# Three long VectorE instructions of a graph-attention kernel read one operand from PSUM instead of SBUF

## The edit

Keys plus edge projections are written back into the PSUM banks of the projections, after the values have been formed from them, and the product with the queries reads them there; the projection of the next group therefore waits for the product (`prod_ready`) and not for the values. The messages take the weights from bank `S` itself, so the next scores go into `S` after the messages (`msg_ready`). The row of numbers 0 to 127 is copied once into `S`, and the comparison of ranks reads it there; it moves ahead of `difference`, which waits for it.

```diff
             def scores_to_rows(g, b):
                 hold(eng, alpha_ready, HALVES * (g + 1), passed)
                 if seen(g):
-                    hold(eng, peaks_sb, g, passed)
+                    hold(eng, msg_ready, HALVES * g, passed)
...
                 if part == 0 and seen(n, 2):
-                    eng.wait_ge(ve_ready, n - 1)
+                    eng.wait_ge(prod_ready, n - 1)
...
             eng.wait_ge(rows_named, 2)
+            eng.tensor_copy(S[:, 3 * P:], row_no).then_inc(edge_made, 1)
+            eng.wait_ge(edge_made, 2)
+            prob_of = S[:, P:P + SG].rearrange("p (t h) -> p t h", t=G)
...
                 eng.wait_ge(e_ps, n + 1)
-                eng.tensor_tensor(kj[h], kv[b][:, half(h), 0:D], e4, ALU.add).then_inc(kj_ready, 1)
                 if seen(g, 2):
                     eng.wait_ge(msg_ready, n - 3)
                 eng.tensor_tensor(ve[b][:, half(h)], kv[b][:, half(h), D:], e4, ALU.add).then_inc(ve_ready, 1)
+                eng.wait_ge(ve_ready, n + 1)
+                eng.tensor_tensor(e4, kv[b][:, half(h), 0:D], e4, ALU.add).then_inc(kj_ready, 1)
 
             def product(g, b, h):
-                eng.wait_ge(kj_ready, HALVES * g + h + 1)
-                eng.tensor_tensor(kj[h], kj[h], q[b][:, half(h)], ALU.mult).then_inc(prod_ready, 1)
+                n = HALVES * g + h
+                eng.wait_ge(kj_ready, n + 1)
+                if seen(n, 2):
+                    eng.wait_ge(alpha_ready, n - 1)
+                eng.tensor_tensor(kj[h], E_ps[h].rearrange("p (t c) -> p t c", t=HT), q[b][:, half(h)], ALU.mult)\
+                   .then_inc(prod_ready, 1)
...
-                eng.tensor_tensor(same[b], row_no.rearrange("p (o n) -> p o n", o=1).to_broadcast([P, G, P]),
+                eng.tensor_tensor(same[b], S[:, 3 * P:].rearrange("p (o n) -> p o n", o=1).to_broadcast([P, G, P]),
                                   per_tile(rank_f, g, P), ALU.is_equal).then_inc(same_ready, 1)
...
             def difference(g):
                 eng.wait_ge(peak_ready, g + 1)
+                eng.wait_ge(same_ready, g + 1)
...
-                eng.tensor_copy(msg[b][:, :, D:MSG], S[:, P:P + SG].rearrange("p (t h) -> p t h", t=G))\
-                   .then_inc(weights_sb, 1)
+                eng.tensor_copy(msg[b][:, :, D:MSG], prob_of)
...
-                eng.wait_ge(weights_sb, g + 1)
 
             def messages(g, b, h):
                 eng.tensor_tensor(msg[b][:, half(h), 0:D].rearrange("p t (h c) -> p t h c", h=H),
                                   ve[b][:, half(h)].rearrange("p t (h c) -> p t h c", h=H),
-                                  per_head(msg[b][:, half(h), D:MSG], HT), ALU.mult).then_inc(msg_ready, 1)
+                                  per_head(prob_of[:, half(h)], HT), ALU.mult).then_inc(msg_ready, 1)
...
                 if exists(f):
+                    same_nodes(f, c)
                     difference(f)
                 mix_slot(mix, 2)
                 if exists(g):
                     neighbours(g, b, u)
-                if exists(f):
-                    same_nodes(f, c)
```

More of the change, by code:

```diff
@@ L580, in edges_and_mix @@
     peak_ready, diff_ready, prob_ready, back_ps = sem("peak_ready"), sem("diff_ready"), sem("prob_ready"), sem("back_ps")
-    weights_sb, peaks_sb, same_ready = sem("weights_sb"), sem("peaks_sb"), sem("same_ready")
+    peaks_sb, same_ready = sem("peaks_sb"), sem("same_ready")
     msg_ready, u_ps, u_sb = sem("msg_ready"), sem("u_ps"), sem("u_sb")
@@ L1123, in step @@
                     eng.tensor_tensor(hb, hb, b2, ALU.add).then_inc(edge_made, 1)
-                    eng.wait_ge(edge_made, 2)
+                    eng.wait_ge(edge_made, 3)
             for g in range(2):
```

## The program it belongs to

```python
kj = k[src] + e                                   # e = edge_attr @ We
alpha = jnp.einsum('ehc,ehc->eh', q[dst], kj) / jnp.sqrt(jnp.float32(C))
amax = jax.ops.segment_max(alpha, dst, num_segments=n)
ea = jnp.exp(alpha - amax[dst])
denom = jax.ops.segment_sum(ea, dst, num_segments=n)
alpha = ea / (denom[dst] + 1e-16)
msg = (v[src] + e) * alpha[:, :, None]
out = jax.ops.segment_sum(msg, dst, num_segments=n)
```

## Where the time went without the edit

| what | before |
|---|---|
| time, median of 3 (lowest to highest) | 3759.39 us (3752.52 to 3760.47) |
| profiled execution: time, span | 3769.34 us, 3767.6 us |
| busy: PE, VectorE (DVE), GpSimd (POOL), ScalarE (ACT) | 70%, 66%, 60%, 34% |
| L698 gathers of keys and values, whole run | x832, mean 1127 ns |
| L700 gathers of queries, whole run | x832, mean 1116 ns |
| L1022 keys times queries, L1077 messages times weights | x208 each, mean 1202 and 1206 ns |
| L1044 equal ranks, 1500 to 2500 us | x44, mean 1217 ns |
| L1015, L1018 (one operand in PSUM) | x208 each, mean 1215 and 1212 ns |
| VectorE L991 waiting for VectorE L989, 1500 to 2500 us | 6.7 us in 44 waits |
| DMA, mean over the span | 196 GB/s |

### One profiled run, no edit

How to read it: one execution, slowest core, us unless ns; L and a number is a source line. 1 busy time by engine, 2 the same in 40 slices (tenths; PEclk the granted TensorE clock), 3 DMA queues, 4 the chain that set the end, 5 groups by cost and what they waited for, 6 DMA issues and landing times. The chain is left out here.

```text
span 3767.6 us, 52077 instructions
## 1 busy us (share of the span) xinstructions
PE 2652.7 (70%) x12692; PEld 2115.5 (56%) x12693; DVE 2496.1 (66%) x5370; ACT 1279.3 (34%) x2908; POOL 2272.6 (60%) x2072
## 2 busy tenths in 40 slices
PE   6777567788787878788878788878751033099992
PEld 2333356666666666666666666666640023089992
DVE  5777567777777777777777777777754675134444
ACT  3444133343343334444443343334310011034441
POOL 1222477777777777777777777777751522723331
PEclk8999888899999999989998899999985555599996
DMA  6333677777788878788888788888761422522226
GB/s 182 109 109 109 204 218 244 241 247 245 243 254 250 259 243 250 245 246 255 260 254 250 245 249 251 259 249 253 241 196 30 149 66 70 164 74 72 70 71 221
DMA packets 391631, 738.91 MB, mean 196 GB/s; under 512 B 55215, under 2 KB 274011, under 8 KB 378156
## 3 DMA queue, kind: packets, MB, share of 16 engines
q1 hardware_dynamic: 249788, 353.91, 31.6%
q0 software_dynamic: 120928, 365.60, 30.1%
q10 hardware_dynamic: 20880, 19.01, 1.7%
HBM read 528.29 MB, written 211.02 MB: 196 GB/s over the span
## 5 line engine op out<-in xcount | busy, mean ns | idle before, releaser
L698 POOL DMA_INDIRECT arena<-kv_d,arena x832 | 937.6, 1127 | 254.4 <-issue 252.6
L700 POOL DMA_INDIRECT arena<-q_d,arena x832 | 928.6, 1116 | 253.6 <-issue 253.3
L777 PE MATMUL banks<-arena 128*128 128x256 f32 x3328 | 782.5, 383 | 30.6 <-DMA arena<-in_edge_cols 26.8
L777 PEld LDWEIGHTS banks<-arena 128*128 128x128 f32 x3328 | 624.4, 193 | 121.7 <-issue 16.3
L803 PE MATMUL banks<-arena 128*128 128x273 f32 x1664 | 522.6, 443 | 39.2 <-ACT arena L905 35.6
L803 PEld LDWEIGHTS banks<-arena 128*128 128x128 f32 x1664 | 305.9, 208 | 194.1 <-ACT arena L905 155.5
L905 ACT ACTIVATE arena<-banks 128x273 f32<-128x273 f32 x832 | 324.5, 400 | 188.9 <-PE banks L803 170.3
L1015 DVE TENSOR_TENSOR arena<-arena,banks 128x1024 f32<-128x1024 f32 x208 | 252.7, 1215 | 191.9 <-DMA arena<-q_d,arena 189.3
L361 PE MATMUL banks<-arena 128*128 128x512 f32 x588 | 270.6, 611 | 78.1 <-DVE arena L449 77.0
L790 PE MATMUL banks<-ident,arena 64*128 64x64 f32 x104 | 30.3, 291 | 394.4 <-ACT arena L896 394.4
L1499 POOL DMA_INDIRECT y_d<-arena x105 | 125.1, 1191 | 281.9 <-DVE arena L1810 207.7
(11 more groups left out here) (261 smaller groups left out, 4372.9 us busy)
## 6 DMA issues: line engine op xcount, KB each, us to landing
part_d<-arena SPq DMA_DIRECT2D x104, 1092.0 KB, 8.5
arena<-in_edge_cols SPq DMA_DIRECT2D x104, 1024.0 KB, 11.5
slot_d<-arena SPq DMA_DIRECT2D x105, 136.0 KB
arena<-slot_d SPq DMA_DIRECT2D x105, 136.0 KB, 2.1
arena<-kv_d,arena POOLq DMA_INDIRECT x832, 7.8
arena<-q_d,arena POOLq DMA_INDIRECT x832, 6.5
kv_d<-arena SPq DMA_DIRECT2D x49, 256.0 KB, 2.0
arena<-y_d SPq DMA_DIRECT2D x7, 1792.0 KB, 10.5
```

The costliest lines, as they stand in the source:

```text
L698: eng.indirect_dma_start(kv[b][:, t], None, kv_d, bass.IndirectOffsetOnAxis(src_c[b][:, t:t + 1].bitcast(I32), 0)).then_inc(done, 16)
L700: eng.indirect_dma_start(q[b][:, t], None, q_d, bass.IndirectOffsetOnAxis(dst_c[b][:, t:t + 1].bitcast(I32), 0)).then_inc(done, 16)
L777: mm = eng.matmul(E_ps[h][:, t * D:(t + 1) * D], ea[b][:, c, e:e + P], we[:, c], start=c == 0, stop=c == KD - 1)
```

## Timing with the edit

New time over old: 1.004, so close to no change.

The changed kernel takes 3774.6 us (median of 6, 3770.44 to 3779.0) against 3760.67 us before (median of 6): ratio 1.004, 95% interval 1.0027 to 1.0052. The forecast was 3770 us in a range of 3690 to 3815 us.

What follows compares the result with a forecast made beforehand. GpSimd's gathers were taken as the pace, with the VectorE, ScalarE and TensorE chain, some 43 us a pair, as second limit. -115 + 120 and a few us for PSUM's slower access gave 3770 us, range 3690 to 3815.

Steps and rivals of the forecast that it cites:

- a longer chain: VectorE's scores through exponential, TensorE and ScalarE back to VectorE: lengthened, with the other step, 2.3 us a pair, some 120 us.
- the comparison's price: Rank comparison ahead of the difference: 1.4 us of the chain, and the difference's wait once more in the other step.
- Gathers get cheaper: GpSimd in the edge stage: gathers come near 0.96 us, a group's 16 with gaps to about 20.5 us.
- What that is worth: VectorE's waits for gathers in the edge stage: 2.2 us a pair, at most about 115 us over 52 pairs.
- The self-waits: VectorE waiting on itself, keys for values: 0.23 us each, three times a pair, and the difference's wait once more.
- two ways to end faster: TensorE's shorter idle keeps its clock up, or a ScalarE table load hides the comparison: about 3690 us; chance of faster 0.36.

Runs made afterwards that it cites:

- keys undone: The changed kernel with keys times queries undone alone: keys go to SBUF ahead of the values, the product reads two SBUF operands; 3841.09 us, ratio 1.023.

## Review

### Why the forecast came out right

The forecast was a small loss: what VectorE no longer waits for gathers, 115 us, would be given back by a longer chain, 120 us. The kernel lost 14 us. The main cause is the second half of that sum: the comparison of ranks, moved ahead of the difference (scores less the largest of each destination), stands in the chain from VectorE's scores through ScalarE's exponential to TensorE, and costs some 120 us, while the rest of the change, cheaper gathers above all, gains 104. (A pair is two groups' steps, a long one and a short one, with one tile of the mixer.) With the comparison alone put back to its old place, and its operand in SBUF, the changed kernel took 3652.4 us instead of 3774.6, and the comparison moved alone in the kernel before, operands untouched, cost 0.63% (3779.4 against 3756.7 us). So the mechanism was the forecast one. That 3770 us came within 5 us is partly luck: the gain was put 24 us too low and the comparison's price some 35 us too low, and the two errors offset each other.

- Gathers get cheaper: right. The mean went from 1115 to 968 ns where 960 was expected, and GpSimd stopped being the pace (127.5 us of waits for VectorE in 1000 us, 0.3 before). A group's 16 gathers at 0.96 us and 0.30 us of issue come to 20.2 us, not the 20.5 of the forecast, on which nothing else of it rests. The Trainium skill's "SBUF — State Buffer", section "Who interferes with whom", states that a VectorE instruction with two SBUF inputs contends with GpSimd's reads and one with at most one, outside VectorE's 2-port modes (which that section says a `tensor_tensor`, as here, does not have), does not; the trace agrees, with 1.89 us for a gather under the comparison before and 0.96 us under the one after.
- What that is worth: put somewhat low. With the comparison put back, the rest of the change gained 104 us; the forecast's terms for that are 115 less some 35 for VectorE's waits on itself, 80 us. But it counted every pair alike. The steps without the mixer, in the last five of which VectorE had waited 29.5 us for gathers, gained 29 us; the pairs with it lost 33.
- The comparison's price was put too low: 1.4 us in one step of a pair and 0.23 in the other, 85 us in all. It costs some 120 us, 2.5 us a pair (46.3 against 43.8 us with the comparison put back). In the long step VectorE's part of the chain grew by 1.30 us, but only 0.82 us of it count against the kernel with the comparison put back: there the exponential starts when ScalarE's table load for it ends (1.28 us long), and in the changed kernel it waits 0.82 us longer for the difference. In the short step the forecast saw only a self-wait, because VectorE had no idle there; but the comparison used to stand between the difference and L966 and covered ScalarE's table load, the exponential, and the mixer's two activations for which L966 waits. Moved ahead, it leaves VectorE idle for 1.24 us a pair (27.2 us in 22). About 0.5 us more came from TensorE's clock (5.28 to 5.70 us and 9.67 to 9.74 us for what follows L790, where TensorE turns the weights). The three make 2.55 us.
- The self-waits were put too high: 0.23 us each was forecast, and the starts of the two sums moved apart by 0.12 us.
- The forecast named two ways to end faster. That the comparison hides behind a table load of ScalarE came true for about 0.5 us of its 1.30 us in the long step and not in the short one. That TensorE idles less ahead of the exponential's result and keeps its clock was half right. In the long step its idle ahead of L790 shrank from 5.8 to 3.6 us and what follows from 9.95 to 9.74 us. In the short step the idle grew from 1.7 to 2.8 us, and what follows from 5.02 to 5.70 us (all means of 49). Eight spare matmuls in that idle brought the changed kernel to 3689.7 us, so the clock is worth some 85 us here; but the kernel before lost to it too, and the change moved the balance by only 0.47 us a pair, some 23 us.

Why the comparison had to move can be read from the change: it now reads bank S, into which TensorE turns the weights. The Trainium skill's "PSUM — Partial Sum Buffer", section "PSUM bank collisions raise a hardware error", asks that engines be ordered by bank and group of 32 partitions (by bank alone in its simple form), not by address. No run here shows a collision; a PSUM operand with the comparison in its old place was not tried on the chip.

Open: why with keys undone what follows L790 takes over 5.2 us in 47 of 49 short steps and in the changed kernel in 30, after idles of the same length (2.7 and 2.8 us). The keys need not be the cause: a trace of the kernel before with only the comparison moved has the same two stretches (7.29 and 10.19 us, over 5.2 us in 47 of 49 short steps, in an execution of 3855.4 us), with its keys untouched. Open too is how much of the 120 us belongs to the comparison's place and how much to its operand, since the changed kernel was not run with the place alone undone.

### What to carry to other kernels

When an engine that is always busy is relieved, ask first how long the others waited for it: 2.2 us a pair here bounded the gain at 115 us, and 104 came. Then follow each instruction that the relief moves, for what it now delays, for what it used to cover, and for what covers it (a table load covered 0.5 us a pair here). An operand moved to a PSUM bank that another engine writes may bring a new order of the instructions with it, as here: take the ones that cost no move (keys and messages here, 104 us with the comparison left alone) and leave the one that does. An idle of TensorE on the path was paid twice here, in the wait and in the clock after it.

### What the runs showed of the hardware

- After idles of 2.7 to 2.9 us the same eight TensorE records took between 2.41 and 4.01 us, from step to step and in two kernels; with spare matmuls in the idle they took 2.41 us and the granted clock of the stretch was 1.00 (2.4 GHz) instead of 0.92. Useless work of 3.6 us a step made the kernel some 85 us faster.
- A VectorE instruction that reads and writes PSUM (L1022, 128x1024) took 1229 ns against 1217 ns for the one that reads PSUM and writes SBUF (L1020, same kernel): 12 ns.
- Releasing TensorE earlier (scores into S earlier, and the messages' weights again from SBUF) made the kernel 25 us slower; its idle ahead of L790 in the long step grew from 3.6 to 5.0 us, and slower matmuls behind it are 16 of the 25 us.
- A gather of 128 rows kept GpSimd 0.96 us under a comparison with one operand in SBUF and 1.89 us when it began 0.17 us into one with both there.
- ScalarE's table load before the exponential took 1.28 us; where VectorE's result came before its end, the load and not the result set the start of the exponential.
